# First transfers in order of need, and the input's transposes copied before the first rounding

## The chip, the cores and the metric

The kernel runs on the 8 cores of one Trainium2 chip, with no exchange between them. Its time is that of the slowest core, in device microseconds. A core has five engines that run beside each other, each through its own list of instructions in order: TensorE (PE in the rows, its weight loads PEld), VectorE (DVE), ScalarE (ACT), GpSimd (POOL) and SyncE (SP), which here only issues transfers. An engine waits where its list says so, on counters (semaphores) that other engines or transfers raise.

## The reference

The input x is (4, 512, 128). Two layers run one after the other; each normalises its input, and adds an attention part and a feed-forward part to x:

```
xn = layernorm(x)
x  = x + L0_attn(xn) + L0_ffn(xn)
xn = layernorm(x)
x  = x + L1_attn(xn) + L1_ffn(xn)
```

- L0_attn: query 0 of a sequence attends to all 512 keys with weights of its own (`in_w_cls`); queries 1 to 511 attend to a window of 16 keys on either side (`in_w_loc`), 16 heads of 8.
- L0_ffn: a router scores 16 experts per token (distance to a key vector, a product with `rw`, the bias `rb`), keeps the best 4 with softmax weights, and adds their outputs; an expert is 128 to 512, exact GELU, 512 to 128.
- L1_attn: causal attention with rotary positions, 16 query heads over 4 key heads.
- L1_ffn: a feed-forward with weights rounded to -1, 0, 1.

## The kernel before

Two cores share one sequence of the batch. Each computes layer 0 for all 512 tokens of its sequence and layer 1 for half of the queries. Activations are held transposed (128 features on the partitions, 512 tokens along the row).

The start is a chain over the engines. SP issues x as its first transfer (L327). DVE takes the statistics (L607 and on) and writes four tiles of xn (L602). TensorE, which has run 20 warm-up products of a matrix of ones until then (L971), transposes the tiles (L977). ScalarE copies the result from PSUM to `xn_t` (L435, recorded at its helper's line L418). DVE splits `xn_t` into a rounded high part and a low part (L624, L625). Meanwhile TensorE starts the router's sum with two small products (L984, and L986, which reads `rb`), and then, in list order: the class query (L990), the class keys (L992, 512 columns; both read `wt_cls`), the router's product (L995), the class scores (L1002), the first two chunks of expert 0 (L1027 to L1029) and the local projections (L1010, L1014; they read `wt_loc`, and `bias_loc` is added by DVE). A float32 matmul shows as two instructions in the trace.

Then comes a loop over 16 experts, written out by hand, in which TensorE computes hidden chunks (`hidden`), outputs of the expert before (`output`) and, between them, the windowed attention. The weights of an expert are two transfers of 256 KB, w1 and w2, into three buffers each. For w1 ScalarE rounds a high part (`high_w1`, L418 in the trace) and POOL subtracts it to get the low part (`low_w1`, L398); TensorE needs both for the first chunk of that expert. The router's result goes out to DRAM and comes back spread over all partitions in transfers of 1 MB (`gates`, L355), four experts each.

SP issues all transfers but five, in the order of its list; a wait in it holds everything behind. Before the change it issues: x, cols (router keys and biases), w1 and w2 of expert 0, rb, wt_cls, w1 and w2 of expert 1, wts1 (layer 1's weights, 672 KB), b2_1, cb16 (attention masks, 960 KB), w1 and w2 of expert 2, turns (rotary tables, 512 KB). It then waits for the gates and goes on with the gate transfers and experts 3 to 15. ScalarE's queue issues cf32 (the identity for transposes and other constants), wt_loc (256 KB) and bias_loc (384 numbers, the same for all 128 partitions, 192 KB written). ScalarE's first two computing steps are in this order:

```
            high_w1(0)
            act.wait_ge(xnT_full, 1)
            copy(xn_t[:, WIN:WIN + S], bank(MISC)).then_inc(xnT_done, 1)
```

Of the kernel before, what the change touches and what calls it, by code (L numbers as in the profile page):

```python
# [20 lines left out]
P = 128  # L21
# [79 lines left out]
def build(nc, t):  # L101

    with ExitStack() as ctx:
        def sb(name, shape, dt=F32):
            return ctx.enter_context(nc.sbuf_tensor(name, shape, dt))

        def sem(name):
            return ctx.enter_context(nc.semaphore(name))
# [17 lines left out]
        turns = sb("turns", [P, N_ROPE])  # L126
# [3 lines left out]
        ones = sb("ones", [P, P])  # L130
# [6 lines left out]
        wt_loc = sb("wt_loc", [P, 4 * P])  # L137
        wt_cls = sb("wt_cls", [P, 4 * P])
        bias_loc = sb("bias_loc", [P, 3 * P])
# [99 lines left out]
        w1_arrived = [sem(f"w1_arrived{n}") for n in range(WBUF)]  # L239
# [30 lines left out]
        H_BANK, Y_BANK, S_BANK, MISC = 0, 2, 3, 7  # L270
# [9 lines left out]
        def bank(i):  # L280
            return ps[:, i, :]
# [13 lines left out]
        def queries(tile):  # L295
            return QT if tile < NQ - 1 else LAST
# [4 lines left out]
        def nat_view(u):  # L301
            n, _, _, m = NATS[u]
            return bank(NAT_BANK + u % 2).rearrange("p (m w) -> p m w", m=m)
# [20 lines left out]
        @block.sync  # L324
        def _(sp):

            sp.dma_start(x_in[:, :, :], t["x"].rearrange("(t p) d -> p t d", p=P)).then_inc(x_arrived, 16)  # L327
            sp.dma_start(cols[:, :], t["cols"]).then_inc(cols_arrived, 16)

            def weights(e):  # L330

                if e >= WBUF:
                    sp.wait_ge(w1_ready, e - WBUF + 1)
                sp.dma_start(w1_f[:, e % WBUF, :], t["w1"][e]).then_inc(w1_arrived[e % WBUF], 16)
                if e >= WBUF:
                    sp.wait_ge(chunk_done, (e - WBUF + 1) * FC)
                sp.dma_start(w2_f[:, e % WBUF, :], t["w2"][e]).then_inc(w2_arrived[e % WBUF], 16)

            weights(0)
            sp.dma_start(rb[:, :], t["rb"].rearrange("(a n) -> a n", a=1)).then_inc(rout_arrived, 16)  # L340
            sp.dma_start(wt_cls[:, :], t["wt_cls"]).then_inc(wcls_arrived, 16)
            weights(1)
            sp.dma_start(wts1[:, :], t["wts1"]).then_inc(wts1_arrived, 16)
            sp.dma_start(b2_1[:, :], t["b2_1"].rearrange("(a n) -> a n", a=1)).then_inc(wts1_arrived, 16)
            sp.dma_start(cb16[:, :].bitcast(U16), t["c_b16"]).then_inc(cb16_arrived, 16)
            weights(2)
            sp.dma_start(turns[:, :], t["c_rope"]).then_inc(rope_arrived, 16)

            sp.wait_ge(gates_out, 16)
            def gates(n):  # L350
                if n >= 2:

                    sp.wait_ge(prod_full, (n - 1) * GATE_GROUP)
                es, at = slice(n * GATE_GROUP, (n + 1) * GATE_GROUP), n % 2 * GATE_GROUP
                sp.dma_start(gate_b[:, at:at + GATE_GROUP, :].rearrange("p e n -> p (e n)"),  # L355
                             gates_dram[es, :].rearrange("e n -> (e n)").rearrange("(a n) -> a n", a=1)
                             .broadcast_to([P, GATE_GROUP * S])).then_inc(gate_arrived[n], 16)

            gates(0)
            gates(1)  # L360
            for e in range(WBUF, E):
                weights(e)
                if e in (GATE_GROUP + 2, 2 * GATE_GROUP + 2):
                    gates(e // GATE_GROUP + 1)
            for n in range(SLOTS1):

                sp.wait_ge(small_read, SMALL.index(f"final {n}") + 1)
                sp.dma_start(t["out"][n], outs[:, n, :]).then_inc(out_sent, 16)
            sp.wait_ge(out_sent, 16 * SLOTS1)
# [46 lines left out]
        def _(act):  # L416
            def copy(out, in_):
                return nc.scalar.activation(out, in_, ACT.Copy)  # L418

            act.dma_start(cf32[:, :], t["c_f32"]).then_inc(cf32_arrived, 16)  # L420
            act.dma_start(wt_loc[:, :], t["wt_loc"]).then_inc(wloc_arrived, 16)
            act.dma_start(bias_loc[:, :], t["b_loc"].rearrange("(a n) -> a n", a=1).broadcast_to([P, 3 * P])
                          ).then_inc(wloc_arrived, 16)


            def high_w1(e):
                act.wait_ge(w1_arrived[e % WBUF], 16 * (e // WBUF + 1))
                if e >= 2:

                    act.wait_ge(h_full, (e - 1) * FC)  # L430
                copy(w1_h[:, e % 2, :], w1_f[:, e % WBUF, :]).then_inc(w1_high, 1)

            high_w1(0)
            act.wait_ge(xnT_full, 1)
            copy(xn_t[:, WIN:WIN + S], bank(MISC)).then_inc(xnT_done, 1)  # L435

            act.wait_ge(kc_full, 1)
            nc.scalar.activation(kt_cls, bank(S_BANK), ACT.Identity, bias=bias_cls[:, 1:2]).then_inc(kc_done, 1)
# [48 lines left out]
            for s in range(E):  # L487
                u = s - FIRST_SLOT
                if 0 <= u < UNITS0:
# [4 lines left out]
                    n = queries(u // 2)  # L494
# [470 lines left out]
        def _(pe):  # L965
            mm, tr = nc.tensor.matmul, nc.tensor.transpose
# [8 lines left out]
            for i in range(TT):  # L975
# [9 lines left out]
               start=True, stop=False)  # L985
            mm(bank(Y_BANK)[:, 0:TT * E], ones[0:1, :], rb[:, :].unsqueeze(1).broadcast_to([1, TT, E]), start=False, stop=False)  # L986

            pe.wait_ge(wcls_arrived, 16)
            pe.wait_ge(xnT_done, 1)
            mm(bank(S_BANK + 2)[:, 0:1], wt_cls[:, 0:P], xn_t[:, WIN:WIN + 1], start=True, stop=True).then_inc(qc_full, 1)  # L990
# [3 lines left out]
            for i in range(TT):  # L994
                ins = mm(bank(Y_BANK)[:, i * E:(i + 1) * E], xn_t[:, WIN + i * P:WIN + (i + 1) * P], rout_g[:, 0, :],  # L995
                         start=False, stop=i == TT - 1)
# [246 lines left out]
            for n in range(SLOTS1):  # L1243
                ins = mm(bank(SMALL_BANK)[:, TT * 2 * GW + n * P:TT * 2 * GW + (n + 1) * P], xq_t[:, n * P:(n + 1) * P], wq1,
                         start=True, stop=True)
# [236 lines left out]
```

## Time and profile before

| | |
|---|---|
| time, median of 3 runs | 222.8 us (222.51 to 223.09) |
| the profiled execution's own time | 221.93 us |
| its longest span of a core (core 3, the page's) | 220.1 us |
| spans of cores 0 to 7 | 218.8, 219.7, 213.8, 220.1, 220.1, 216.9, 216.3, 219.3 us |
| their mean granted TensorE clock | 0.971, 0.975, 0.998, 0.976, 0.969, 0.976, 0.976, 0.976 |
| busy on core 3: PE, DVE, ACT, POOL | 94%, 64%, 57%, 19% of the span |
| the chain that ended last, core 3 | PE 87%, DVE 7%, issue 3%, DMA 2% |
| POOL's low part of an expert's w1 (L398), mean of 16 | 1277 ns |

The span runs from a core's first instruction to its last. The granted clock is the share of full speed that the chip let TensorE have; it has two levels, 1.00 (2.4 GHz) and 0.50 (1.2 GHz), so a mean between them says for how long it was at the lower one. In a chain of waits, "issue" is time for which the profile shows no releaser.

### The profile page before, as it was taken

What the parts mean: (1) busy time and instruction counts of PE and PEld (TensorE: products, weight loads), DVE (VectorE), ACT (ScalarE), POOL (GpSimd) and SP (SyncE); (2) the same over time, 40 slices, a digit from 0 to 9 for tenths busy, and PEclk for the clock granted to TensorE, in tenths of its full rate; (3) what the DMA queues carried; (4) which work ended last, traced back from release to release, by engine and by line L of the source; (5) the groups of instructions that cost most, each with busy time, mean ns of one, the idle gap of its engine ahead of it and who ended that gap; (6) DMA issues with size and microseconds to landing.
All of it is one profiled execution on the core that took longest, in us unless ns stands there. A gap on an engine that the chain in (4) does not pass through costs nothing.

```text
span 220.1 us, 3664 instructions; the slowest of 8 cores (213.8 to 220.1 us)
## 1 busy us (share of the span) xinstructions
PE 207.2 (94%) x1356; PEld 133.9 (61%) x1356; DVE 141.0 (64%) x359; ACT 124.5 (57%) x192; POOL 42.6 (19%) x52
## 2 busy tenths in 40 slices
PE   8569999899999999999999999999999899899993
PEld 8446876575566666666666755665658876543332
DVE  0836786467677867866876776566546978686012
ACT  2013755458878878779679688683701250073750
POOL 7020201213224223322422332242200000000000
PEclk9955999999999999999999999999999999999999
DMA  4798074212207303307212023010000000000000
GB/s 114 125 334 325 7 279 165 82 19 81 95 8 271 105 3 95 96 4 262 87 36 95 15 83 97 0 51 1 0 0 3 0 0 0 3 0 0 0 4 24
DMA packets 7206, 16.35 MB, mean 74 GB/s; under 512 B 899, under 2 KB 1924, under 8 KB 6676
## 3 DMA queue, kind: packets, MB, share of 16 engines
q1 hardware_dynamic: 6724, 15.50, 21.0%
q10 hardware_dynamic: 464, 0.61, 1.7%
q8 instruction: 11, 0.18, 0.3%
q14 instruction: 7, 0.06, 0.1%
HBM read 15.94 MB, written 0.16 MB: 73 GB/s over the span
## 4 chain that ended last, share of the span: by engine, by line
PE 87%; DVE 7%; issue 3%; DMA 2%; DVEq 0%
PE ps L1051 21%; PE ps L1027 7%; PE ps L1029 7%; PE ps L1028 7%; PE ps L1279 3%; PE ps L1118 3%; PE ps L1315 3%; PE ps L1327 3%; DMA x_in<-in_x 2%; PE ps L1156 2%; PE ps L1046 2%; PE ps L1142 2%; PE ps L1281 2%; PE ps L1115 2%; PE ps L1138 2%
## 5 line engine op out<-in xcount | busy, mean ns | idle before, releaser
L463 ACT ACTIVATE hid_f<-ps,cols 128x512 f32<-128x512 f32 x64 | 42.2, 678 | 32.3 <-PE ps L1029 32.2
L1051 PE MATMUL ps<-hid_f,w_f 128*128 128x512 f32 x98 | 51.4, 609 | 0.6 <-issue 0.5
L1027 PE MATMUL ps<-xh_t,w_l 128*128 128x512 f32 x64 | 39.8, 622 | 0.0
L398 POOL TENSOR_TENSOR w_l<-w_f,w_h 128x512 fp32r<-128x512 f32 x16 | 20.4, 1277 | 70.2 <-ACT w_h L418 70.2
L452 ACT ACT_TABLE_LOAD x26 | 33.4, 1283 | 0.5
L411 POOL TENSOR_TENSOR acc<-acc,prod 128x512 f32<-128x512 f32 x14 | 17.8, 1268 | 46.4 <-DVE prod L669 46.4
L1029 PE MATMUL ps<-xl_t,w_h 128*128 128x512 f32 x64 | 25.5, 398 | 0.0
L1028 PE MATMUL ps<-xh_t,w_h 128*128 128x512 f32 x64 | 25.5, 398 | 0.0
L1051 PEld LDWEIGHTS ps<-hid_f,w_f 128*128 128x128 f32 x98 | 17.0, 188 | 5.6 <-issue 2.5
L682 DVE TENSOR_TENSOR w_l<-w_f,w_h 128x128 fp32r<-128x128 f32 x15 | 18.7, 1248 | 0.5
L911 DVE TENSOR_REDUCE mx<-ps 128x1 f32<-128x512 f32 (+1 forms) x24 | 15.6, 686 | 5.0 <-PE ps L1281 4.5
L1027 PEld LDWEIGHTS ps<-xh_t,w_l 128*128 128x128 f32 x64 | 12.3, 193 | 10.3 <-issue 8.8
L1028 PEld LDWEIGHTS ps<-xh_t,w_h 128*128 128x128 f32 x64 | 12.4, 194 | 8.1 <-issue 7.4
L669 DVE SCALAR_TENSOR_TENSOR prod<-ps,cols,gate_b 128x512 f32<-128x512 f32 x14 | 10.5, 751 | 9.5 <-PE ps L1048 9.5
L770 DVE TENSOR_REDUCE mx<-ps 96x8 f32<-96x1024 f32 (+1 forms) x12 | 14.2, 1183 | 1.1 <-PE ps L1118 1.1
L1029 PEld LDWEIGHTS ps<-xl_t,w_h 128*128 128x128 f32 x64 | 12.2, 190 | 2.9
L418 ACT ACTIVATE w_h<-w_f 128x512 fp32r<-128x512 f32 x16 | 9.8, 615 | 7.1 <-DMA w_f<-in_w 7.1
L790 DVE STREAM_TRANSPOSE turned<-ps 128x192 f32<-128x192 f32 (+1 forms) x12 | 4.3, 361 | 12.7 <-PE ps L1156 12.7
L566 ACT ACTIVATE prob<-ps 128x1024 f32<-128x1024 f32 x6 | 6.0, 1024 | 10.6 <-PE ps L1315 6.7
L1279 PE MATMUL ps<-k_st,q_st 128*128 128x512 f32 x24 | 11.3, 483 | 0.0
L695 DVE TENSOR_TENSOR hid_l<-hid_f,hid_h 128x512 fp32r<-128x512 f32 x15 | 10.4, 692 | 0.5
L495 ACT ACTIVATE prob<-ps 128x768 f32<-128x768 f32 (+1 forms) x12 | 8.9, 740 | 1.3
(234 smaller groups left out, 332.9 us busy)
## 6 DMA issues: line engine op xcount, KB each, us to landing
w_f<-in_w SPq DMA_DIRECT2D x32, 256.0 KB, 2.9
gate_b<-gates_scratch SPq DMA_DIRECT2D x4, 1024.0 KB, 6.7
cb<-in_c_b SPq DMA_DIRECT2D x1, 960.0 KB, 10.6
wts<-in_wts SPq DMA_DIRECT2D x1, 672.0 KB
turns<-in_c_rope SPq DMA_DIRECT2D x1, 512.0 KB, 10.9
x_in<-in_x SPq DMA_DIRECT2D x1, 256.0 KB, 4.6
wt_loc<-in_wt_loc ACTq DMA_DIRECT2D x1, 256.0 KB, 5.7
wt_cls<-in_wt_cls SPq DMA_DIRECT2D x1, 256.0 KB, 10.1
```

What stands on the lines that cost most here:

```text
L398: g.tensor_tensor(w1_l[:, e % 2, :], w1_f[:, e % WBUF, :], w1_h[:, e % 2, :].bitcast(F32), ALU.subtract).then_inc(w1_ready, 1)
L411: g.tensor_tensor(acc[:, :], acc[:, :], prod[:, (s - 2) % 2, :], ALU.add).then_inc(acc_done, 1)
L452: nc.scalar.activation(table[:, 1:2], table[:, 0:1], func).then_inc(table_in, 1)
L463: ins = nc.scalar.activation(hid_f[:, u % RING, :], bank(H_BANK + u % 2), ACT.Gelu, bias=b1[:, u:u + 1])
L682: ins = v.tensor_tensor(w2_l[:, s % 2, k * P:(k + 1) * P], w2_f[:, s % WBUF, f * P:(f + 1) * P], w2_h[:, s % 2, k * P:(k + 1) * P].bitcast ...
L770: link(v.tensor_reduce(mx[0:n, p, 0:2 * GH], quad()[0:n, :, 0:2 * P].rearrange("p i (a k) -> p i a k", k=P), AX.X, ALU.max, negate=True))
L911: v.tensor_reduce(mx[:, n, :].rearrange("p (g k) -> p g k", g=G)[:, g, k:k + m], nat_view(u), AX.X, ALU.max, negate=True).then_inc(max1_do ...
L1027: mm(dst, w1_l[:, s % 2, fs], xh_t[:, :], start=True, stop=False)
L1028: mm(dst, w1_h[:, s % 2, fs], xh_t[:, :], start=False, stop=False)
L1029: mm(dst, w1_h[:, s % 2, fs], xl_t[:, :], start=False, stop=True).then_inc(h_full, 1)
L1051: mm(bank(Y_BANK), w2_f[:, s % WBUF, f * P:(f + 1) * P], hid_f[:, u % RING, :], start=f == 0, stop=f == FC - 1).then_inc(chunk_done, 1)
L1279: mm(dst, q1_st[:, n, g * P:(g + 1) * P], k1_st[:, kv:kv + m, 0:w], start=True, stop=False, skip_group_check=True)
```

## The change

The transfers of the first microseconds get another order, and most of them another time of issue. Before any wait SP issues x, cols, rb, w1 of expert 0 and wt_cls. When w1 of expert 0 has landed it issues wt_loc and bias_loc (no longer on ScalarE's queue); when wt_cls has landed, the others: w1 of expert 1, w2 of expert 0, wts1, b2_1, w2 of expert 1, w1 of expert 2, cb16, w2 of expert 2. turns moves behind the first two gate transfers. `weights` is cut into `weights_1` and `weights_2`, which the loop over the experts calls one after the other as before. ScalarE copies the transposes before it rounds w1 of expert 0. TensorE gets three products of ones, 128x128 each, between L986 and L990, into a PSUM bank that is overwritten later.

```
-            def weights(e):
-
+            def weights_1(e):
                 if e >= WBUF:
                     sp.wait_ge(w1_ready, e - WBUF + 1)
                 sp.dma_start(w1_f[:, e % WBUF, :], t["w1"][e]).then_inc(w1_arrived[e % WBUF], 16)
+
+            def weights_2(e):
                 if e >= WBUF:
                     sp.wait_ge(chunk_done, (e - WBUF + 1) * FC)
                 sp.dma_start(w2_f[:, e % WBUF, :], t["w2"][e]).then_inc(w2_arrived[e % WBUF], 16)
 
-            weights(0)
             sp.dma_start(rb[:, :], t["rb"].rearrange("(a n) -> a n", a=1)).then_inc(rout_arrived, 16)
+            weights_1(0)
             sp.dma_start(wt_cls[:, :], t["wt_cls"]).then_inc(wcls_arrived, 16)
-            weights(1)
+
+            sp.wait_ge(w1_arrived[0], 16)
+            sp.dma_start(wt_loc[:, :], t["wt_loc"]).then_inc(wloc_arrived, 16)
+            sp.dma_start(bias_loc[:, :], t["b_loc"].rearrange("(a n) -> a n", a=1).broadcast_to([P, 3 * P])
+                         ).then_inc(wloc_arrived, 16)
+            sp.wait_ge(wcls_arrived, 16)
+            weights_1(1)
+            weights_2(0)
             sp.dma_start(wts1[:, :], t["wts1"]).then_inc(wts1_arrived, 16)
             sp.dma_start(b2_1[:, :], t["b2_1"].rearrange("(a n) -> a n", a=1)).then_inc(wts1_arrived, 16)
+            weights_2(1)
+            weights_1(2)
             sp.dma_start(cb16[:, :].bitcast(U16), t["c_b16"]).then_inc(cb16_arrived, 16)
-            weights(2)
-            sp.dma_start(turns[:, :], t["c_rope"]).then_inc(rope_arrived, 16)
+            weights_2(2)
...
             gates(0)
             gates(1)
+            sp.dma_start(turns[:, :], t["c_rope"]).then_inc(rope_arrived, 16)
             for e in range(WBUF, E):
-                weights(e)
+                weights_1(e)
+                weights_2(e)
...
             act.dma_start(cf32[:, :], t["c_f32"]).then_inc(cf32_arrived, 16)
-            act.dma_start(wt_loc[:, :], t["wt_loc"]).then_inc(wloc_arrived, 16)
-            act.dma_start(bias_loc[:, :], t["b_loc"].rearrange("(a n) -> a n", a=1).broadcast_to([P, 3 * P])
-                          ).then_inc(wloc_arrived, 16)
...
-            high_w1(0)
             act.wait_ge(xnT_full, 1)
             copy(xn_t[:, WIN:WIN + S], bank(MISC)).then_inc(xnT_done, 1)
+            high_w1(0)
...
+            for i in range(3):
+                mm(bank(H_BANK)[:, 0:P], ones[:, :], ones[:, :], start=True, stop=True)
             pe.wait_ge(wcls_arrived, 16)
             pe.wait_ge(xnT_done, 1)
```

## Rows read from the trace of the kernel before

**Rows 1.** List of cores: span of a core, its mean granted clock.

```profile
core 0: 218.8 us, clock 0.971
...
core 2: 213.8 us, clock 0.998
core 3: 220.1 us, clock 0.976
...
core 6: 216.3 us, clock 0.976
```

**Rows 2.** Chain of waits, core 3, first 24 us: start, duration (us), what.

```profile
0.74 4.60 DMA x_in<-in_x
...
9.56 1.01 PE ps L977 x4
10.56 2.24 issue
```

**Rows 3.** Timeline, core 3: start, duration (us), engine, line, operation, [idle before, releaser].

```profile
3.18 0.35 SPq L341 DMA_DIRECT2D wt_cls<-in_wt_cls  x1
...
10.60 0.63 ACT L418 ACTIVATE w_h<-w_f 128x512 fp32r<-128x512 f32 x1 [7.05 <-DMA w_f<-in_w]
...
11.13 0.58 ACT L418 ACTIVATE xn_t<-ps 128x512 f32<-128x512 f32 x1
...
14.46 2.06 PE L992 MATMUL ps<-xn_t,wt_cls 128*128 128x512 f32 x2
...
22.16 1.89 PE L1010 MATMUL ps<-wt_loc,xn_t 128*128 128x256 f32 x8
```

**Rows 4.** Transfers, core 3, first 30 us: size, us from issue to landing.

```profile
wt_cls<-in_wt_cls SPq DMA_DIRECT2D x1, 256.0 KB, 10.1
```

**Rows 5.** Stretches, core 3: length, busy PE, PEld, DVE, ACT, POOL, clock, DMA, GB/s.

```profile
0.00:4.00 4.00, 2.98 (x14) 2.98 (x15) 0.00 (x0) 1.28 (x1) 3.47 (x18) 1.00 0.38 93
...
12.00:20.00 8.00, 7.20 (x19) 4.25 (x20) 3.76 (x19) 0.91 (x2) 0.57 (x1) 0.50 1.02 346
```

**Rows 6.** Timeline, core 2.

```profile
8.27 1.01 PE L977 MATMUL ps<-cf,xn 128*128 128x128 f32 x4 [0.72 <-DVE xn L602]
...
10.06 0.38 PE L990 MATMUL ps<-xn_t,wt_cls 128*128 128x1 f32 x2
10.30 1.11 PE L992 MATMUL ps<-xn_t,wt_cls 128*128 128x512 f32 x2
...
15.83 1.96 PE L1010 MATMUL ps<-wt_loc,xn_t 128*128 128x256 f32 x8 [1.01 <-ACT prob L443]
```

**Rows 7.** Timeline, core 6.

```profile
8.13 1.01 PE L977 MATMUL ps<-cf,xn 128*128 128x128 f32 x4 [0.69 <-DVE xn L602]
...
10.64 1.29 PE L992 MATMUL ps<-xn_t,wt_cls 128*128 128x512 f32 x2
...
17.95 2.04 PE L1010 MATMUL ps<-wt_loc,xn_t 128*128 128x256 f32 x8
```

**Rows 8.** Timeline, core 0.

```profile
12.02 2.06 PE L992 MATMUL ps<-xn_t,wt_cls 128*128 128x512 f32 x2
...
20.09 2.62 PE L1010 MATMUL ps<-wt_loc,xn_t 128*128 128x256 f32 x8
```

**Rows 9.** Stretch of the warm-up, core 3, line L971 alone: PE, PEld, clock, DMA, GB/s.

```profile
5.00:7.00 2.00, 2.00 (x21) 2.00 (x20) 1.00 0.64 168
```

**Rows 10.** Transfers, core 1, first 32 us.

```profile
bias_loc<-in_b_loc ACTq DMA_DIRECT2D x1, 192.0 KB, 10.4
```

**Rows 11.** Timeline, core 3: weights of expert 3, issue and rounding.

```profile
28.97 0.43 SPq L334 DMA_DIRECT2D w_f<-in_w  x1
...
40.56 0.62 ACT L418 ACTIVATE w_h<-w_f 128x512 fp32r<-128x512 f32 x1
```

**Rows 12.** Expert weights as a tile, core 3, issues from 28 to 38 us.

```profile
DMA to landing us min/median/max: 2.5/2.9/7.0
```

**Rows 13.** Stretch, core 6; columns as in rows 5.

```profile
11.00:13.00 2.00, 2.00 (x9) 1.46 (x7) 1.04 (x4) 0.69 (x1) 0.00 (x0) 0.61 1.02 317
```

## The prediction

> **What bounds the kernel now.** I read the list of cores first, because the time is that of the slowest: cores 3 and 2 run the same program with spans of 220.1 and 213.8 us and mean granted clocks of 0.976 and 0.998 [rows 1]. Then the chain of waits over the first 24 us of core 3. It starts with the landing of x at 5.34 us (0.74 + 4.60), goes through the layer norm to the transposes of L977, which end at 10.57 us; then TensorE stands still for 2.24 us [rows 2]. The timeline says why ScalarE is no help there: it rounds the first expert weights (10.60 us, on the landing of that transfer) ahead of the copy of the transposes at 11.13 us [rows 3]. The list of transfers says what else TensorE lacks: wt_cls lands 10.1 us [rows 4] after its issue at 3.18 us [rows 3], so at 13.3 us. In the same stretch the granted clock falls: half of full speed (1.2 GHz instead of 2.4) from 12 to 20 us [rows 5].
>
> I use two landmarks: the start of L992, the first long matmul, and the start of L1010, the local projections. On core 3 they stand at 14.46 and 22.16 us [rows 3], on core 2 at 10.30 and 15.83 [rows 6], on core 6 at 10.64 and 17.95 [rows 7], on core 0 at 12.02 and 20.09 [rows 8]. Span minus L1010 is 197.9, 198.0, 198.4 and 198.7 us. So behind L1010 all cores cost the same within 0.8 us: whatever is won in front of it is won in the span, and the change touches little behind it. From L992 to L1010 it is 5.53 us at full clock (core 2), 7.31 us where the clock falls during it (core 6), 8.07 us where it is low throughout (core 0).
>
> **The change part by part, on core 3.**
>
> Transfer of x. It shares the first microseconds with cf (234 columns of float32, 117 KB, issued with it), and before also with wt_loc and bias_loc from ScalarE's queue; these two are now held back. Lower bound of the landing: by 4.0 us the core had moved 93 GB/s x 4.0 us = 372 KB [rows 5], which is x and cf together (256 + 117 KB). Upper bound: 5.34 us, nothing won. Cores 2 and 6 begin their transposes at 8.27 and 8.13 us, 4.2 us after an x of about 4.0 us [rows 6, 7], so such a landing exists. I take 4.5 us, nearer to the lower end, with some room for pieces of cols between: 0.85 us won. The 4.2 us from x to L977 is DVE work that does not change, so L977 runs from 8.7 to 9.7 us.
>
> The Trainium skill (DMA: Bandwidth & Descriptors, "Queues, rings and completion order") says that each DMA engine goes round the queues that have work, packet by packet. By that rule x would be in as soon as x and cf are through, at about 4.1 us by core 3's traffic, and the total would be 0.4 us lower than mine. The rows of before fit it without showing it: x came at 5.34 us with three transfers on the other queue.
>
> Copy ahead of rounding. The copy takes 0.58 us [rows 3] and starts when L977 ends: xn_t is ready at 10.35 us instead of 11.71. The rounding (0.63 us) goes behind it, to 11.0 us, and POOL's low part (1277 ns in the table above) to 12.3 us. ScalarE's next job needs the end of L992 (after 12 us), and the first expert matmul stands behind L992, L995 and L1002, so this costs nothing; POOL's part is what would be late next.
>
> rb and wt_cls earlier. rb goes in front of the weights, wt_cls is the fifth SP transfer instead of the sixth, and no w2 stands before it. L984 waits for the router keys, which DVE writes right behind the last xn, and for rb, which had 830 KB of SP's own transfers in front of it; that is the 2.24 us of [rows 2]. Now L984 and L986 can follow L977 at once: on core 2 L990 begins 0.78 us after the end of L977 (9.28 to 10.06) [rows 6]. wt_cls needs to be in by 10.9 us. What is ahead of it is 690 KB and it holds 256 KB itself; even the 93 GB/s of the slow start gives about 10 us, and on core 2 L990, which reads it, began at 10.06 us with 700 KB more (w2, wt_loc, bias_loc) queued around it [rows 6]. I charge no wait; the cover ends if it lands as late as before, which is rival D.
>
> Three extra matmuls. They are six instructions; in the warm-up 21 such take 2.0 us at full clock [rows 9], so 0.095 each and 0.57 us together, twice that (1.2 us) at half clock. L986 ends about when xn_t is ready, so they stand wholly on the path: +0.57 us. The bounds are 0 (they fit into a wait for xn_t) and 1.2.
>
> L992 then begins at 9.7 + 0.78 + 0.57 + 0.24 (L990 to L992 on core 2) = 11.3 us instead of 14.46: 3.2 us won, 0.85 of it by x and the rest from the stall.
>
> Held transfers. Behind SP's waits stand wt_loc, bias_loc, five halves of expert weights, wts1, b2_1 and cb16: some 3.4 MB, or 10 us at the 346 GB/s of [rows 5]. Issued from about 6 to 7 us they are in at 17 to 20 us. L1010 needs wt_loc and bias_loc at 17 to 19 us; the slowest bias_loc of before took 10.4 us from its issue [rows 10], which would make 17 us. I take 0, the price is in rival E. The gate transfers behind them on the same queue wait for gates that are computed behind L1010, and find it empty.
>
> turns behind the gates. 512 KB now stand in front of the weights of expert 3, 1.5 us at 346 GB/s. These were issued at 28.97 us, took 7.0 us, and are read at 40.56 us [rows 11, 12]: 4.6 us of slack swallow it. turns itself is read only after the last expert. Cost 0; beyond 4.6 us of delay each microsecond counts.
>
> **The clock decides the rest.** Its half-speed stretch costs 1.8 to 2.5 us between L992 and L1010. The rows do not let me say that it goes. After the change all cores have a gap of 0.7 to 1.2 us between the warm-up and L977, then near-continuous small work. Cores 2 and 6 had such gaps, 0.72 and 0.69 us [rows 6, 7]; core 2 kept full clock, core 6 fell to a mean of 0.61 from 11 to 13 us [rows 13]. The extra matmuls take idle time out of the stretch before L990. That makes the fall rarer per core, but the time is the maximum over eight, and seven of eight fell before (mean clocks under 0.98 in the table above, against 0.998 of core 2). I hold it likelier that at least one of the eight still falls, at about L992, and returns before L1010, as on core 6.
>
> **Sum and rivals.** The profiled execution took 221.93 us, 1.8 more than its span; the median of the runs is 222.8, 0.9 above it. I subtract the change in span from the median.
> - B, forecast: L992 at 11.3, 7.31 to L1010, 198.4 behind it: span 217.0, 3.1 less, 219.7 us. With core 0's 8.07 and 198.7 it is 220.8, with x at 4.0 it is 219.2. Chance 0.55.
> - A, no core falls: 11.3 + 5.53 + 198.0 = 214.8, 5.3 less, 217.5 us. For it: core 2 and the fuller stretch; against: seven of eight. Chance 0.25.
> - C, x comes no earlier, as its queue's own cf and the neighbours' traffic hold it, and the clock is low throughout: 12.15 + 8.07 + 198.7 = 218.9, 1.2 less, 221.6 us. For it: the slow start is there in core 3's first 4 us already. Chance 0.12.
> - D, the change doesn't do what it says: wt_cls lands as late as before because the slow rate of the first 10 us is not due to what was queued with it. L992 stays near 14.4: 222.8 us. Against it: core 2 could read the same transfer 3.2 us earlier than core 3, and less stands in its way now. Chance 0.05.
> - E, slower: SP's wait for the first weights puts bias_loc so late that L1010 waits for it. It decides from the point where bias_loc lands after 22.16 us, 15 us behind its new issue; at 24 us the span is 1.8 us longer, 224.6 us. Against it: 10.4 us was the worst. Chance 0.03.
>
> A measurement of this kernel tells about 0.3% (0.7 us) from no change. A, B and C lie beyond it: faster 0.92; D is same, 0.05; E slower, 0.03. The likeliest is B, 219.7 us, its own range 219.2 to 220.8. The range goes from just under A to just over C, 217.0 to 221.7.
>
> **What would show it.** x in by 4.5 us on the slow cores; L984 right behind L977; xn_t copied before w_h; L992 at about 11.3 us on the slowest core; 5.5 or 7.3 us from there to L1010; 198 us behind it. All eight clocks at 0.99 or more would make A right and B wrong. An idle TensorE at L990 for want of wt_cls would show D, one at L1010 with ScalarE done for some time would show E. L977 still at 9.5 us on some core would show that x was not won.

## The result, and the profile after

The changed kernel takes 219.61 us (median of 4 runs, 218.85 to 221.33), the kernel before 222.94 us in the same series. The ratio is 0.9865, with an interval of 0.9831 to 0.9899. The forecast was 219.7 us. In some executions the cores of one die are slower than the rest; ratios, counts and means over executions leave these out, and from the profile of e9, which is one of them, only landings and waits are read.

The profiled execution took 220.21 us; its longest span is 218.4 us. The list of cores, answering to [rows 1]:

```profile
core 0: 215.3 us, clock 0.997
core 1: 218.4 us, clock 0.970
core 2: 217.3 us, clock 0.990
core 3: 214.6 us, clock 0.992
core 4: 214.4 us, clock 0.999
...
core 6: 216.9 us, clock 0.982
```

Core 1 is the last one. Its chain of waits answers to [rows 2]. In the changed kernel the transposes are L985, the two small products L992 and L994, the extra products L997, the class query L1000, the class keys L1002, the local projections L1020; ScalarE's copies are recorded at L429, POOL's low part at L409.

```profile
0.74 3.69 DMA x_in<-in_x
...
8.65 1.01 PE ps L985 x4
9.66 0.27 PE ps L992 x2
...
10.29 1.08 PE ps L997 x6
...
11.60 1.92 PE ps L1002 x2
...
19.74 2.43 PE ps L1020 x8
```

The 2.24 us of "issue" behind the transposes are gone: L992 follows at once. The timeline of core 1 has the rest; it answers to [rows 3].

```profile
2.63 0.43 SPq L342 DMA_DIRECT2D wt_cls<-in_wt_cls  x1
...
8.65 1.01 PE L985 MATMUL ps<-cf,xn 128*128 128x128 f32 x4 [1.50 <-DVE xn L610]
...
9.70 0.60 ACT L429 ACTIVATE xn_t<-ps 128x512 f32<-128x512 f32 x1 [7.20 <-PE ps L985]
...
10.19 0.62 ACT L429 ACTIVATE w_h<-w_f 128x512 fp32r<-128x512 f32 x1
...
10.22 1.15 PE L997 MATMUL ps<-ones 128*128 128x128 f32 x6
...
11.46 2.05 PE L1002 MATMUL ps<-xn_t,wt_cls 128*128 128x512 f32 x2
...
19.53 2.63 PE L1020 MATMUL ps<-wt_loc,xn_t 128*128 128x256 f32 x8
```

The copy now stands ahead of the rounding. L992 now waits for nothing on any core; before, it (there L984) waited on six of eight, on cores 1, 3, 4 and 7 for 0.9 to 3.5 us. From the class keys to the local projections it is 19.53 - 11.46 = 8.07 us, as on core 0 before [rows 8]. The transfers of core 1 answer to [rows 4 and 10], its stretches to [rows 5]:

```profile
wt_cls<-in_wt_cls SPq DMA_DIRECT2D x1, 256.0 KB, 5.5
bias_loc<-in_b_loc SPq DMA_DIRECT2D x1, 192.0 KB, 5.7
```

```profile
0.00:4.00 4.00, 2.98 (x14) 2.98 (x15) 0.00 (x0) 1.28 (x1) 3.47 (x18) 1.00 0.42 111
...
12.00:20.00 8.00, 8.00 (x20) 4.69 (x19) 5.22 (x24) 3.13 (x7) 0.71 (x1) 0.50 1.00 327
```

wt_cls takes 5.5 us instead of 10.1, and TensorE is busy all through 12 to 20 us, but at the lower level of the clock. Core 3 did not lose its clock (answers to [rows 6]):

```profile
4.12 0.87 DVE L615 BATCH_NORM_STATS2 st<-x_in 128x6 f32<-128x128 f32 x4 [4.12 <-DMA x_in<-in_x]
...
8.32 1.01 PE L985 MATMUL ps<-cf,xn 128*128 128x128 f32 x4
...
10.81 1.10 PE L1002 MATMUL ps<-xn_t,wt_cls 128*128 128x512 f32 x2
...
16.34 1.97 PE L1020 MATMUL ps<-wt_loc,xn_t 128*128 128x256 f32 x8 [1.02 <-ACT prob L451]
```

**Where the time came from.** The span is the sum of four pieces: x in; x to the class keys; class keys to local projections; the rest. Read on every core of both profiles, as means over the eight cores:

| us, mean of 8 cores (range) | before | after |
|---|---|---|
| x in | 4.64 (3.94 to 5.64) | 4.68 (4.12 to 5.36) |
| x to class keys | 7.88 (6.2 to 10.35) | 6.92 (6.68 to 7.50) |
| class keys to local projections | 7.36 (5.53 to 8.08) | 6.56 (5.52 to 8.07) |
| from there to the end | 198.2 | 198.1 (197.87 to 198.87) |

So the mean core won 1.0 us in the stretch behind x and 0.8 us from the clock, which is low throughout or in part on five cores (1, 2, 5, 6, 7) instead of seven. x itself came no earlier. The two profiled executions differ by 1.7 us (221.93 and 220.21 us), the medians by 3.3 us, so this table accounts for the profiles and not for the whole ratio; and the time is the slowest core's, not the mean core's.

### The profile page after: what moved, and what is told of

Its sections match the earlier page's. It is cut to its first block, busy times and chain, and to the rows that moved or that the text cites. A ratio compares the mean times of both kernels' runs of the same rounds, so it can differ in the third digit from the quotient of the medians.

```text
span 218.4 us, 3676 instructions; the slowest of 8 cores (214.4 to 218.4 us)
## 1 busy us (share of the span) xinstructions
PE 208.3 (95%) x1362; PEld 134.9 (62%) x1362; DVE 141.2 (65%) x359; ACT 124.4 (57%) x192; POOL 43.1 (20%) x52
## 4 chain that ended last, share of the span: by engine, by line
PE 89%; DVE 7%; DMA 2%; issue 2%; DVEq 0%
PE ps L1061 21%; PE ps L1037 8%; PE ps L1039 7%; PE ps L1038 7%; PE ps L1289 3%; PE ps L1128 3%; PE ps L1325 3%; PE ps L1337 3%; PE ps L1166 2%; PE ps L1056 2%; PE ps L1152 2%; PE ps L1291 2%; PE ps L1125 2%; PE ps L1148 2%; DMA x_in<-in_x 2%; PE ps L1058 2%
## 5 line engine op out<-in xcount | busy, mean ns | idle before, releaser
L409 POOL TENSOR_TENSOR w_l<-w_f,w_h 128x512 fp32r<-128x512 f32 x16 | 20.9, 1309 | 67.7 <-ACT w_h L429 67.7
L1037 PEld LDWEIGHTS ps<-xh_t,w_l 128*128 128x128 f32 x64 | 12.3, 193 | 10.3 <-issue 8.8
L1039 PEld LDWEIGHTS ps<-xl_t,w_h 128*128 128x128 f32 x64 | 12.3, 192 | 2.9
L1289 PE MATMUL ps<-k_st,q_st 128*128 128x512 f32 x24 | 11.3, 483 | 0.0
L429 ACT ACTIVATE w_h<-w_f 128x512 fp32r<-128x512 f32 x16 | 9.8, 615 | 0.0
```

What stands on the lines that cost most here:

```text
L409: g.tensor_tensor(w1_l[:, e % 2, :], w1_f[:, e % WBUF, :], w1_h[:, e % 2, :].bitcast(F32), ALU.subtract).then_inc(w1_ready, 1)
L1037: mm(dst, w1_l[:, s % 2, fs], xh_t[:, :], start=True, stop=False)
L1039: mm(dst, w1_h[:, s % 2, fs], xl_t[:, :], start=False, stop=True).then_inc(h_full, 1)
L1289: mm(dst, q1_st[:, n, g * P:(g + 1) * P], k1_st[:, kv:kv + m, 0:w], start=True, stop=False, skip_group_check=True)
```

## The experiments

The theory after the result: the gain is the order of the transfers (the stall of TensorE behind the transposes goes), the clock decides what is left, and x's landing is chance. The rivals: the gain is the hold, or ScalarE's order, or the extra products. Each ratio below is to the kernel before in the same series.

| kernel | ratio | interval |
|---|---|---|
| the change | 0.9865 | 0.9831 to 0.9899 |
| e1, no extra products | 0.9857 | 0.9824 to 0.9890 |
| e2, rounding ahead of the copy as before | 0.9962 | 0.9940 to 0.9985 |
| e3, transfers as before | 0.9995 | 0.9979 to 1.0010 |
| e4, no hold | 0.9890 | 0.9854 to 0.9927 |
| e5, gap filled, extra products | 0.9831 | 0.9789 to 0.9872 |
| e6, gap filled, no extra products | 0.9825 | 0.9779 to 0.9872 |
| e7, e2 with POOL held | 0.9865 | 0.9820 to 0.9910 |
| e8, x alone in front | 0.9816 | 0.9778 to 0.9855 |
| e9, turns behind expert 3's w1 | 0.9909 | 0.9875 to 0.9944 |
| e10, e8 and e9 together | 0.9756 | 0.9729 to 0.9783 |
| e11, e10 without the extra products | 0.9769 | 0.9745 to 0.9793 |
| e12, e6 and e9 together | 0.9793 | 0.9779 to 0.9808 |

**e1: the three extra products taken out.**

```
-            for i in range(3):
-                mm(bank(H_BANK)[:, 0:P], ones[:, :], ones[:, :], start=True, stop=True)
```

> The changed kernel without its three extra products of ones in front of the class query. If they only cost time (0.94 us at full clock in the changed kernel's trace), the first long matmul starts 0.6 to 0.9 us earlier after x than now (6.7 to 7.3 us after x now), the clock falls on about as many cores as now (5 of 8), and the ratio to the kernel before goes from 0.987 to about 0.983. If they hold the clock up, it falls on 7 or 8 cores, more of them for the whole stretch of 8.07 us, and the ratio rises to about 0.990 or more.

From x to the class keys it takes 6.19 to 6.23 us instead of 6.68 and more: the products cost 0.5 us on the path, close to the 0.57 forecast. The clock falls on five cores, as with them, and the total cannot be told from that of the change.

**e2: ScalarE rounds before it copies, as before.** All else is the change.

```
+            high_w1(0)
             act.wait_ge(xnT_full, 1)
             copy(xn_t[:, WIN:WIN + S], bank(MISC)).then_inc(xnT_done, 1)
-            high_w1(0)
```

> The changed kernel with ScalarE's old order: it rounds the first weights, then copies the transposes. My theory: the first weights now land at 6 to 7.5 us, ahead of the transposes' end at 9.3 to 10.6 us, so the rounding is over before the copy can start, and POOL is through with its part earlier too; the copy begins at the same time, ratio as for the change, 0.987. Rival: the order itself was worth the 0.6 us that the rounding takes, ratio about 0.990.

It loses nearly the whole gain, more than I had allowed for on either side. ScalarE is not late: it rounds at 6.8 to 7.6 us, long before the transposes are there. What is late is the layer norm. Timeline of e2, core 5:

```profile
7.85 0.16 DVE L597 SCALAR_TENSOR_TENSOR nt_a<-nt_a,ve 128x4 f32<-128x4 f32 x1
...
7.86 1.28 POOL L409 TENSOR_TENSOR w_l<-w_f,w_h 128x512 fp32r<-128x512 f32 x1 [2.87 <-ACT w_h L429]
...
8.05 1.11 DVE L598 SCALAR_TENSOR_TENSOR rstd<-nt_a,rstd 128x4 f32<-128x4 f32 x1
...
9.20 0.16 DVE L596 TENSOR_TENSOR nt_a<-rstd 128x4 f32<-128x4 f32 x1
```

DVE's step on 4 columns takes 0.16 us everywhere else in this list and 1.11 us here. It ends at 9.16 us, when POOL's subtraction ends (7.86 + 1.28 = 9.14). The transposes of core 5 begin 5.15 us after x instead of 4.2. The Trainium skill (SBUF — State Buffer, "Who interferes with whom") says that a DVE instruction with two inputs in SBUF and a GpSimd instruction that reads SBUF exclude each other, and that the one that began first keeps the shared ports for its whole length; the trace agrees, with 0.95 us lost in one such step. On seven cores of e2 the transposes begin 5.05 to 5.24 us after x; on core 3 the loss falls inside DVE's last step, the four tiles of xn (2.06 us instead of 1.12), behind the first of them. By this reading the early rounding is harmful only by what it sets off on POOL; e7 tests it. The step itself is 0.9 us, less than half of what e2 loses against the change (1.0% of 222 us, by the middles of the intervals). The rest seems to go with the clock, as the gap ahead of the transposes is longer by the same 0.9 us: over all executions, 33 of 88 cores of e2 have a mean clock below 0.985, against 5 of 32 of the change and 10 of 48 of e4. That is a count, and not a test.

**e3: the kernel before with the new order on ScalarE and the extra products.** SP's and ScalarE's transfers stay as before; ScalarE copies ahead of `high_w1(0)`, and the three products stand ahead of the class query.

> The kernel before with ScalarE's new order and the three extra products, its transfers as they were. My theory: rb and wt_cls still land late (10 us after issue on half of the cores), the first long matmul still waits for them, so it starts at 13.5 to 15 us on the slowest core as before, and the ratio is 0.995 to 1.005. Rival: the order of the copy and the filled clock bring the gain, ratio about 0.987 without any change of the transfers.

No gain in the time. The stall behind the transposes is still there, on six cores of eight (0.6 to 2.0 us). Timeline and transfers of e3, core 5, in the line numbers of the kernel before:

```profile
9.00 1.00 PE L977 MATMUL ps<-cf,xn 128*128 128x128 f32 x4 [1.65 <-DVE xn L602]
...
11.99 0.66 PE L984 MATMUL ps<-rout_g,minus_ones 128*128 128x64 f32 x2 [1.99 <-issue]
```

```profile
wt_cls<-in_wt_cls SPq DMA_DIRECT2D x1, 256.0 KB, 10.1
```

Alone, the new order on ScalarE is worth nothing that can be told (e3) and the new order of transfers 0.4% (e2), both with the extra products; together it is 1.35%. This holds for the slowest core, which makes the time. The mean core does end earlier in e3: over all executions 217.3 us against 218.1 before, while the slowest ends at 220.3 against 220.4. The order of need lets expert 0's first weights land earlier (6.8 to 7.5 us in e2, 8.1 to 10.9 before), and without the new order on ScalarE this sends POOL's subtraction into the layer norm. Which piece of the new order ends the stall (rb ahead of the weights, wt_cls ahead of the second weights, wt_loc and bias_loc off ScalarE's queue) was not separated.

**e4: SP's two waits taken out.**

```
-            sp.wait_ge(w1_arrived[0], 16)
...
-            sp.wait_ge(wcls_arrived, 16)
```

> The changed kernel without SP's two waits: same order of the transfers, nothing held. If the order of need is what counts, rb and wt_cls are in front of the bulk anyway: wt_cls lands by 9 us, the first long matmul starts as in the changed kernel (10.8 to 12.6 us), ratio 0.987. If the hold counts, the slow transfer of bias_loc and the bulk behind it pull wt_cls and x late again on half of the cores (wt_cls at 10 to 13 us), ratio 0.993 to 1.0.

x lands at 4.03 to 5.48 us, as with the hold, wt_cls 5.3 to 7.1 us after its issue (4.6 to 5.7 with it), and x to the class keys stays at 6.68 to 7.12. The intervals overlap: the hold cannot be told from no hold, so what counts is the order.

**e5 and e6: the gap ahead of the transposes filled.** Eight products of ones stand between the warm-up and the transposes, behind a wait for a late DVE step; e6 also drops the three extra products.

```
+            pe.wait_ge(dv, 8)
+            for i in range(8):
+                mm(bank(H_BANK)[:, 0:P], ones[:, :], ones[:, :], start=True, stop=True)
```

> The changed kernel with eight more products of ones between the warm-up and the transposes, started when DVE is through its first Newton step (2.5 us after x), so that they end at about x + 4.0 us, just ahead of the first transpose at x + 4.2 us. If the fall of the clock comes from that gap (0.5 to 2.1 us in the changed kernel), no core falls any more: 5.5 us from the first long matmul to the local projections on all eight, slowest span 214.5 to 215.8 us, ratio about 0.975. If the fall comes from what follows the transposes (small matmuls, the wait for the copy), four or five cores still fall and the ratio stays at 0.985 to 0.990.

> The same without the three products in front of the class query, so the first long matmul comes 0.5 us earlier after x (6.2 instead of 6.7 us, as in the run without them). If the gap ahead of the transposes is what makes the clock fall, still no core falls and the ratio is about 0.973. If the three products are needed as well, some cores fall and it is 0.983 to 0.988.

In both profiles the clock now falls on no core ahead of the local projections: 5.53 us from the class keys on all eight in e5, 5.58 in e6. So on these cores the clock answered to the idle time ahead of the transposes. It is not the only cause of a fall: in e12, with the same filling, one core of eight falls behind the class keys. In e5 the filling products delay the transposes on cores with an early x (up to 8.12 us from x to the class keys). But the total follows only in part: the ratios are 0.9831 and 0.9825 where I expected 0.975 and 0.973. In e6, behind the local projections, four cores take 199.3, 199.8, 199.9 and 202.5 us, and in e5 one takes 200.6, where the changed kernel took 198 to 199.

**e7: as e2, but POOL waits for the copied transposes.**

```
+            pool.wait_ge(xnT_done, 1)
```

> The changed kernel with ScalarE's old order (rounding first), but POOL's subtraction for the low part waits until the transposes are copied. My theory now: the old order cost 0.9 us on every core because POOL's subtraction ran at 7.5 to 8.8 us beside DVE's small steps of the layer norm and held one of them up for its length; with POOL held, transposes begin 4.2 us after x again (5.1 to 5.2 in the run with the old order), the first long matmul 6.7 us after x, ratio 0.985 to 0.989. Rival: the order on ScalarE itself counts; then transposes still begin at x + 4.2 but the copy is late, first long matmul 7.6 us after x, ratio about 0.996.

Timeline of e7, core 3:

```profile
10.69 0.60 ACT L430 ACTIVATE xn_t<-ps 128x512 f32<-128x512 f32 x1 [3.10 <-PE ps L986]
...
11.36 1.26 POOL L409 TENSOR_TENSOR w_l<-w_f,w_h 128x512 fp32r<-128x512 f32 x1 [6.37 <-ACT xn_t L430]
11.42 1.49 DVE L633 CAST xh_t<-xn_t 128x512 fp32r<-128x512 f32 x1 [0.72 <-ACT xn_t L430]
```

The transposes are back at 4.2 us behind x, x to the class keys at 6.68 to 6.73 (7.11 on core 4, whose clock fell ahead of the class keys), and the ratio is that of the change. With POOL kept off the layer norm, the order on ScalarE makes no difference that can be told. This settles e2. POOL's subtraction now holds up DVE's cast instead (1.49 us), which costs nothing here. Two cores of e7 take 200.1 and 200.7 us behind the local projections, by the late wait that e8 shows.

**e8: x alone in front.** cf follows x on SP's queue instead of standing on ScalarE's, and SP issues the first expert weights only when x is in.

```
             sp.dma_start(x_in[:, :, :], ...).then_inc(x_arrived, 16)
+            sp.dma_start(cf32[:, :], t["c_f32"]).then_inc(cf32_arrived, 16)
...
+            sp.wait_ge(x_arrived, 16)
             weights_1(0)
...
-            act.dma_start(cf32[:, :], t["c_f32"]).then_inc(cf32_arrived, 16)
```

> The changed kernel with the constants behind x on SP's queue and the first weights and wt_cls held until x is in, so that x has the transfer engines to itself. If what shares the engines with x sets its landing (my forecast's step), x is in at 3.5 to 4.2 us on all cores instead of 4.1 to 5.4, the slowest core gains about 1 us, ratio about 0.982. If the landing is set by something outside the core's own queues, it stays at 4.0 to 5.4 us and the ratio at 0.987; wt_cls then lands 2.5 to 3 us after x, still ahead of its use at x + 6 us.

x lands at 3.61 to 4.09 us on all cores. The transposes then begin 0.9 us or less after the end of the warm-up, the clock falls on no core, and the local projections begin at 15.8 to 16.3 us on all eight (16.3 to 19.5 in the change). But two cores take 200.4 and 202.5 us behind them. The timeline of e8, core 6, shows what came instead:

```profile
25.46 1.93 SPq L334 DMA_DIRECT2D w_f<-in_w  x1
...
34.93 1.91 PE L1111 MATMUL ps<-cf,nat 128*128 128x128 f32 x16
...
37.76 0.63 ACT L431 ACTIVATE w_h<-w_f 128x512 fp32r<-128x512 f32 x1 [3.02 <-DMA w_f<-in_w]
38.30 1.06 ACT L431 ACTIVATE q_st<-ps 128x512 fp32r<-128x512 f32 x2
...
39.41 0.59 PE L1126 MATMUL ps<-k_st,q_st 32*96 32x128 f32 x8 [2.57 <-ACT q_st L431]
```

```profile
40.00:44.00 4.00, 4.00 (x10) 2.65 (x11) 1.56 (x3) 0.69 (x1) 0.00 (x0) 0.50 0.00 0
```

ScalarE stands at the rounding of expert 3's first weights (w_f), which land 12.3 us after their issue, behind turns. The copy of the attention's queries (q_st) stands behind it in ScalarE's order; TensorE is through with the transposes that feed it (L1111) at 36.84 us, waits 2.57 us for that copy, and then its clock is low as well (0.50 from 40 to 44 us, in the stretch above). The same wait is in e6: 3.1, 3.2, 3.6 and 2.5 us on just the four cores with the long rest.

**e9 to e12: turns behind the first weights of expert 3,** in the change (e9), in e8 (e10), in e8 without the extra products (e11), in e6 (e12).

```
-            sp.dma_start(turns[:, :], t["c_rope"]).then_inc(rope_arrived, 16)
             for e in range(WBUF, E):
                 weights_1(e)
+                if e == WBUF:
+                    sp.dma_start(turns[:, :], t["c_rope"]).then_inc(rope_arrived, 16)
                 weights_2(e)
```

> The changed kernel, with one transfer in another place: turns (512 KB) is issued behind the first weights of expert 3 instead of in front of them. Theory (the late stall is a transfer: ScalarE must round expert 3's first weights before it copies q_st, and where they land after it is free, TensorE stands still for up to 3 us at about 37 us and its clock falls): in the changed kernel only core 6 waited for them, 0.75 us, and core 6 was not the last, so the total stays at 0.985 of before, within 0.984 to 0.988; but no core's ScalarE waits for these weights any more, and from the start of the local projections to the end every core takes 197.8 to 198.9 us. Rival (the late stall is the clock's own doing, or contention that this order does not change): ScalarE waits for them on one or two cores as before, and the total is also 0.985. So the total does not tell them apart here, the landing of expert 3's first weights does: 7 to 9 us from issue by the theory, 11 to 13 us by the rival.

No core's ScalarE waits for these weights; they land 6.8 to 10.2 us after their issue, where the changed kernel had 8.6 to 12.0; that is nearer to the theory's 7 to 9 than to the rival's 11 to 13. The ratio, 0.9909, misses the 0.984 to 0.988 that I had given. It is 0.4% above that of the change, and the intervals overlap, so here the total shows no gain.

> The changed kernel with x alone in front (cf behind x on SP's queue, SP waits for x before the first expert weights) and turns behind the first weights of expert 3. With x alone and turns as in the change, the local projections began at 15.8 to 16.4 us on all eight cores, but from there to the end it took 198.0 us on some cores and 199.0 to 202.5 us on four. Theory (these 1 to 4.5 us are ScalarE's wait for expert 3's first weights, ahead of which turns was put): every core takes 197.8 to 198.9 us behind the local projections, all spans lie at 213.7 to 215.2 us, and the total is 6.5 to 7.5 us below before, ratio 0.967 to 0.972. Rival 1 (the late stall has another cause, the clock or the transfers of the first 20 us): rests up to 202 us again, ratio 0.978 to 0.984. Rival 2 (the transfer behind turns, the second weights of expert 3, becomes late instead): a new wait of TensorE at the second product of expert 3, ratio about 0.975.

This has the lowest ratio: 216.45 us against 222.27. The weights land 7.8 to 10.3 us after issue, no core's ScalarE waits for them, and every core takes 198.0 to 198.3 us behind the local projections. The list of cores of e10:

```profile
core 0: 214.3 us, clock 0.997
...
core 2: 214.3 us, clock 0.999
...
core 4: 213.8 us, clock 0.994
...
core 6: 214.0 us, clock 0.995
core 7: 214.3 us, clock 0.992
```

The rounding and the products that wait for q_st, on core 6 as in e8:

```profile
34.45 0.62 ACT L432 ACTIVATE w_h<-w_f 128x512 fp32r<-128x512 f32 x1
...
37.71 0.39 PE L1127 MATMUL ps<-k_st,q_st 32*96 32x128 f32 x8 [1.06 <-issue]
```

TensorE's 1.06 us there are in the changed kernel too (1.1 us on core 4, whose ScalarE waits for nothing). All eight cores end within 0.5 us of each other; in the changed kernel it was 4.0. The theory holds by its spans and rests. The ratio came out at 0.9756, above the forecast 0.967 to 0.972: the six runs lie at 216.17 to 218.06 us, so 5.8 us under before and not 6.5 to 7.5. That is the 0.975 of rival 2, but its cause is not there: with expert 3's second weights behind turns, every core still takes 198.0 to 198.3 us behind the local projections.

> The same (x alone in front, turns behind the first weights of expert 3), and without the three extra products of ones ahead of the keys' product. Theory 1 (the extra products cost 0.5 us on the path, and the clock does not need them where x comes early, since then the gap behind the warm-up is short): first long product 6.2 us after x instead of 6.7 us, 5.53 us from it to the local projections on all cores, and 0.5 us less in all than the kernel with the products, ratio 0.964 to 0.970. Theory 2 (they keep the clock up): on some cores the clock falls between the first long product and the local projections, 6.4 to 8.1 us there, and the total is 1 to 2 us more than with the products, ratio 0.973 to 0.979.

Neither theory in full. x to the class keys is 6.19 to 6.42 us, 0.5 less in most cores, but the clock falls on two of eight (6.14 and 6.17 us to the local projections, against 5.59 on the others). On two cores ScalarE again waits for expert 3's first weights (0.72 and 1.35 us), which costs nothing there. Spans are 213.4 to 214.0 us, and the totals of e10 and e11 cannot be told apart.

> The changed kernel with the three extra products taken out, eight such products put into the gap ahead of the transposes instead, and turns behind the first weights of expert 3; x as in the change. Without the new place of turns the same kernel kept full clock on all cores up to the local projections, and then lost 1.3 to 4.5 us on four cores at about 37 us. Theory (that loss is ScalarE's wait for expert 3's first weights): rests of 197.8 to 198.9 us on all cores, local projections at 15.5 to 17.3 us depending on when x lands, largest span 216 us, ratio 0.973 to 0.978. Rival (another cause): rests up to 202 us, ratio 0.981 to 0.985 as before.

Rests of 197.9 to 198.4 us on all cores and a largest span of 216.0: the late wait was e6's loss too. The ratio is just above the range. Core 7, the last, had its clock fall for a while behind the class keys (6.20 us to the local projections), with x late (5.26 us); but core 0, at full clock up to the local projections, ends only 0.2 us before it, so this fall does not explain the excess, which stays open.

## Why the prediction was right or wrong, by its steps

**The stall behind the transposes and wt_cls: right.** L992 follows L985 at once, and class keys begin 6.69 us after x at full clock, where the sum had 6.8 (11.3 - 4.5). e3 shows that it needs the order of the transfers. That `rb` was what L984 waited for on core 3 is argued: the profile names no releaser and shows no landing of `rb`, and the router keys were done at 10.35 us, 2.4 us before L984.

**x, 0.85 us won: wrong.** The step failed at "some room for pieces of cols": x lands at 4.68 us on average instead of 4.64, and later than the 4.5 us that I asked for on four cores. Core 1 had moved 111 GB/s x 4.0 us = 444 KB by 4.0 us, more than the 373 KB of x and cf, and its x was not in; so transfers issued behind x had taken part of that traffic. The row that I used said as much: core 3 had moved 372 KB by 4.0 us and its x came at 5.34, so the bytes moved are no bound on when x is in. By the Trainium skill's rule (DMA: Bandwidth & Descriptors, "Queues, rings and completion order"), in the way I applied it, x would have come as soon as x and cf were through; the measurement decides against that use of it. e8 puts cf behind x and holds the weights until x is in, and x comes at 3.6 to 4.1 us. Which of the two edits does it was not separated.

**The copy ahead of the rounding at no cost: right in the sum, wrong in the reason.** I weighed it as a step of ScalarE and looked for what would be late behind it. Its worth lies on another pair of engines: it keeps POOL's subtraction out of DVE's layer norm (e2 loses 0.85 to 1.05 us per core by it ahead of the transposes, e7 wins it back). In the kernel before, the same stall stood on cores 0 and 5 in the router keys, for which L984 waits, and I gave that wait to `rb` alone. The wait is 0.9 us on both cores. It can be seen on core 5, in the timeline of the kernel before:

```profile
8.78 1.36 POOL L398 TENSOR_TENSOR w_l<-w_f,w_h 128x512 fp32r<-128x512 f32 x1 [3.79 <-ACT w_h L418]
...
8.93 1.24 DVE L614 SCALAR_TENSOR_TENSOR rout_g<-cols 128x16 f32<-128x16 f32 x1
```

The first step of the router keys, on 16 columns, takes 1.24 us (0.16 on core 3), and ends with POOL's 1.36 us. In the sum xn_t stands at 10.35 us where 9.7 + 0.58 is 10.28; nothing hangs on it.

**The extra products, 0.57 us: right in size** (0.5 by e1). Whether they keep the clock up could not be seen in the change, where the gap ahead of the transposes lets it fall anyway.

**The held transfers, 0: right** (e4), and rival E is out: bias_loc landed 5.3 to 6.4 us after its issue.

**turns, 0 by a slack of 4.6 us: right in this kernel by a narrow margin, and mis-sized.** I charged 1.5 us for 512 KB. The landing of expert 3's first weights went from 7.85 to 10.1 us on average, and from 6.9 to 12.0 us on core 6, whose ScalarE already waits for it in the changed kernel:

```profile
26.28 1.84 SPq L333 DMA_DIRECT2D w_f<-in_w  x1
...
38.29 0.63 ACT L429 ACTIVATE w_h<-w_f 128x512 fp32r<-128x512 f32 x1 [0.75 <-DMA w_f<-in_w]
```

0.75 us costs nothing there (core 6 takes 197.87 us behind the local projections), but the slack was used up, and the gains in front ran into it (e5 to e8).

**The clock: right in kind, mis-sized.** As in case B it falls on some cores, five, and the last core is one of them. But the step "returns before L1010, as on core 6" failed on core 1: there the granted clock is 0.90 from 10 to 11 us and 0.50 from 11 to 21, so it falls ahead of the class keys (11.46 us) and lasts past the start of the local projections (19.53 us), 8.07 us where the sum has 7.31. The gap ahead of the transposes, which I put at 0.7 to 1.2 us, measured 0.06 to 2.12, since x did not come early while the warm-up ended at 7.1 to 8.3 us. The second figure that I gave for B (8.07 and 198.7) makes a span of 218.1 us, 0.3 under the profile's.

**The sum.** The forecast span was 217.0 us, the profile's is 218.4: 0.76 us too little from the class keys to the local projections, 0.47 behind them, and 0.16 in the class keys' start (11.46 for 11.3). The total agrees better than that, 219.61 for 219.7, because I subtracted from a median 0.9 us above its profiled execution, and the median after lies 0.6 us below its own. Part of the agreement is therefore chance.

## What to carry to other kernels

Follow a step that is moved to the engine that it releases: what an early rounding sets off on POOL can stop DVE, and a trace shows it as one short instruction that takes as long as its neighbour. Where the time is that of the slowest of several cores, compare pieces of the span on all of them; a gain in front counts only if the next wait in line, here a transfer put in front of weights that were still early enough, is moved as well. Read slack where the engine in order stands (ScalarE's rounding), and on the worst core, not on one.

## What the runs showed of the hardware that I had not expected

- DVE and POOL can hold each other up for about a whole instruction: a DVE step of 0.16 us took 1.11 us (e2) and ended within 0.02 us of POOL's subtraction of 1.28 us; on e7's core 3 a cast of 0.43 us took 1.49 us and ended 0.3 us behind POOL's 1.26 us.
- TensorE's clock and the idle time ahead of the transposes. In the profiles of the change, e4, e7, e8 and e10, all with the extra products, 24 cores had 0.90 us or less between the end of the warm-up and the transposes, and none fell ahead of the local projections; 16 cores had 1.03 to 2.24 us, and 12 of them fell. In e1 and e11, without the products, three of ten cores with 0.70 us or less fell. Of the other two kernels with the products, e2 fits (none of two cores, four of six), and in e3, where TensorE idles behind the transposes too, a core with 0.27 us fell. This points to the products doing something for the clock where the gap is short, at 0.5 us each time; it is a count over few cores.
- x of the changed kernel lands at either 4.1 to 4.5 us or 4.8 to 5.4 us, on other cores in each kernel. Why some cores are late stays open; with x alone in front the late group is gone.
